# A four-layer mixture kernel on one core: output weights folded into the values' weights, key sums from columns of ones, centred router weights, scores with keys on partitions

**Profile.** The page is one execution under the profiler, slowest core; times in us unless marked ns, Lnnn a source line. Parts: engine busy times, 40 slices in busy tenths (PEclk is TensorE's granted clock), DMA queues, the critical chain, the costliest instruction groups (busy, mean ns, idle before and its releaser), DMA issues.

```text
span 2082.0 us, 32807 instructions
## 1 busy us (share of the span) xinstructions
PE 1885.0 (91%) x11942; PEld 1683.8 (81%) x11942; DVE 1579.9 (76%) x4165; ACT 1091.3 (52%) x1890; POOL 651.0 (31%) x872
## 2 busy tenths in 40 slices
PE   5888978999999999999579995889999769999996
PEld 4677867998989998898469984779989659999995
DVE  5665637999999999999758874678988736666663
ACT  4554544556656666655456643444544235555552
POOL 3333200123333343334513322123444412322332
PEclk9999989999999999999789997989999679999998
DMA  5545331012212112110234413213322212332210
GB/s 173 175 159 189 135 108 61 21 52 70 84 60 76 55 57 86 55 64 24 88 100 133 134 56 112 72 61 103 95 64 62 75 59 65 100 100 74 67 55 19
DMA packets 132344, 176.86 MB, mean 85 GB/s; under 512 B 11470, under 2 KB 115541, under 8 KB 132056
## 3 DMA queue, kind: packets, MB, share of 16 engines
q1 hardware_dynamic: 121432, 159.74, 24.0%
q0 software_dynamic: 10752, 15.04, 2.2%
HBM read 113.19 MB, written 76.41 MB: 91 GB/s over the span
## 4 chain that ended last, share of the span: by engine, by line
PE 71%; DVE 17%; DMA 4%; issue 4%; ACT 2%; POOL 1%; SPq 1%; POOLq 0%; DVEq 0%; ACTq 0%
PE ps L362 63%; PE ps L386 5%; DVE bst L1346 3%; DMA xa<-in_x 2%; PE ps L657 2%; DVE xl L1360 1%; DVE xl L1365 1%; DVE fl L1534 1%; DVE kl L1371 1%; DVE f1l L1418 1%; DVE xl L1568 1%; POOL d_p L2131 1%; SPq L2259 1%; DVE pay L1654 1%; DVE hl L1434 0%
## 5 line engine op out<-in xcount | busy, mean ns | idle before, releaser
L362 PE MATMUL ps<-wslotA,fh 128*128 128x256 f32 x1792 | 327.5, 283 | 0.0
L362 PEld LDWEIGHTS ps<-wslotA,fh 128*128 128x128 f32 x1792 | 284.1, 191 | 6.8 <-DVE fl L1534 0.2
L1534 DVE TENSOR_TENSOR fl<-fF,fh 128x512 fp32r<-128x512 f32 x320 | 214.7, 684 | 92.7 <-ACT fF L1016 92.7
L2126 POOL TENSOR_TENSOR smalls<-smalls,powers 128x4 f32<-128x4 f32 x104 | 41.2, 396 | 714.0 <-DVE smalls L1349 713.9
L362 PE MATMUL ps<-wslotA,fl 128*128 128x256 f32 x896 | 253.4, 283 | 0.0
L362 PE MATMUL ps<-x2h,wslotA 128*128 128x512 f32 x512 | 181.4, 406 | 0.0
L362 PEld LDWEIGHTS ps<-wslotA,fl 128*128 128x128 f32 x896 | 171.3, 191 | 0.0
L1015 ACT ACTIVATE fh<-ps,b1e 128x512 fp32r<-128x512 f32 x128 | 88.3, 690 | 148.5 <-PE ps L362 146.3
L2131 POOL DMA_INDIRECT d_p<-pay,sut x128 | 137.5, 1074 | 65.1 <-issue 38.5
L362 PE MATMUL ps<-wslotB,fh 128*128 128x256 f32 x768 | 139.8, 283 | 0.0
L362 PE MATMUL ps<-eh,wslotB 128*128 128x512 f32 x384 | 126.6, 396 | 4.1 <-DVE el L1732 4.1
(11 more groups left out here) (349 smaller groups left out, 5424.4 us busy)
## 6 DMA issues: line engine op xcount, KB each, us to landing
stage<-in_w SPq DMA_DIRECT2D x16, 1024.0 KB, 5.7
d_p<-pay SPq DMA_DIRECT2D x24, 528.0 KB, 5.3
pay<-d_p SPq DMA_DIRECT2D x24, 528.0 KB, 3.8
xa<-in_x SPq DMA_DIRECT2D x16, 512.0 KB, 6.3
d_h<-hh SPq DMA_DIRECT2D x16, 512.0 KB, 4.6
d_h<-hl SPq DMA_DIRECT2D x16, 512.0 KB, 2.7
xl<-in_x SPq DMA_DIRECT2D x16, 512.0 KB, 3.9
hh<-d_h SPq DMA_DIRECT2D x16, 512.0 KB, 5.3
```

The source lines that it names most:

```text
L362: return pe.matmul(o, a, b, start=start, stop=stop, skip_group_check=True)
L1534: ve.tensor_tensor(fl[n % 2][:, half(k)], fF[n % 2][:, half(k)], f32(fh[n % 2][:, half(k)]), ALU.subtract).then_inc(S["low"], 1)
L2126: last(po.tensor_tensor(t[:, 8:12], mv_of(t)[:, :, 1], eps, ALU.add))
```

**Timings so far.**

| what | value |
|---|---|
| median of 3 runs | 2090.1 us (2085.8 to 2090.33) |
| the profiled execution's own time | 2084.03 us |
| its span | 2082.0 us |
| TensorE (PE) busy | 1885.0 us, 91% |
| its weight loads (PEld) busy | 1683.8 us, 81% |
| VectorE (DVE) busy | 1579.9 us, 76% |
| ScalarE (ACT) busy | 1091.3 us, 52% |
| GpSimd (POOL) busy | 651.0 us, 31% |
| chain that ended last | PE 71%, DVE 17%, DMA 4%, issue 4% |
| mean granted TensorE clock | 0.942 of full speed |

**Reference program.**

```python
# layer 0 attention (window of 16 tokens before the own one)
scores = einsum('bsh,bswh->bsw', x, k_win) * h ** (-0.5)
scores = where(valid[None], scores, -inf)
attn_out = einsum('bsw,bswh->bsh', softmax(scores, axis=-1), k_win)
x1 = layernorm(x + attn_out, g1, be1)
...
# layer 0 router; the second router is the same on xt @ wg
tokens = layernorm(tokens, ln_gamma, ln_beta)
logits = tokens @ gate_weight.T
top1 = argmax(logits, axis=-1)
...
# layer 1 attention (linear)
q, k, v = split(einsum('bnd,ed->bne', x, W_qkv), 3, axis=-1)
q = relu(q) + EPS
k = relu(k) + EPS
kv = einsum('bnd,bne->bde', k, v)
z = 1.0 / (einsum('bnd,bd->bn', q, k.sum(axis=1)) + EPS)
attn = einsum('bnd,bde,bn->bne', q, kv, z)
out = einsum('bne,fe->bnf', attn, W_out) + b_out
```

**Change tried.** Five things are done. (1) In the window attention the scores are computed with keys on partitions (128 keys by 144 queries), so their exponentials serve as the weights of the next product without a transpose; a fixed bound of -16 in the exponent takes the place of the row's maximum; the row sums come from a column of ones beside the values, whose tiles are 258 wide; and the product goes to two units of PSUM instead of one. (2) W_out is multiplied into the values' rows of W_qkv once, ahead of the linear attention, instead of into the state of each batch. (3) The sums over keys come from two columns of ones beside the values, instead of from matmuls of their own. (4) The router's weights are centred over the features once, so that the logits are made from the unnormalised tokens and scaled by the reciprocal deviation afterwards. (5) Buffers and semaphores follow. The core of the diff:

```diff
+        kvl = [tile("kvl0", 9, R), tile("kvl1", 10, R)]
+        kvh = [at(f"kvh{i}", TILES_AT + 11 * PAGE + i * 4 * 1032, 1028, R) for i in range(2)]
...
                 evacuated("XT", g)
                 ps = unit("SC", g)
-                q, before = xT[g % 2], xT[(g - 1) % 2]
-                for c in range(2):
-                    b = before[:, c * 512 + 480:c * 512 + 512] if g % 2 else q[:, c * 512:c * 512 + 32]
-                    mm(ps[:, 0:32], q[:, c * 512:c * 512 + 128], b, c == 0, c == 1)
-                for c in range(2):
-                    mm(ps[:, 32:160], q[:, c * 512:c * 512 + 128], q[:, c * 512:c * 512 + 128], False, c == 1)
-                for i in range(1, 4):
+                q, before = xT[g % 2], xT[(g - 1) % 2 if g % 2 else 0]
+                for i in range(4):
+                    n = 144 if i < 3 else 128
                     for c in range(2):
                         o = c * 512 + i * 128
-                        t = mm(ps[:, i * 256:i * 256 + 160], q[:, o:o + 128], q[:, o - 32:o + 128], c == 0 and i == 2, c == 1)
+                        mm(ps[:, i * 256:i * 256 + n], q[:, o:o + 128], q[:, o:o + n], c == 0 and i % 2 == 0, c == 1)
+                for c in range(2):
+                    t = mm(ps[:, 896:912], before[:, c * 512 + 384:c * 512 + 512], q[:, c * 512:c * 512 + 16], False, c == 1)
                 t.then_inc(S["sc"], 1)
 
-            def p_t(g):
+            def attend(g):
                 pe.wait_ge(S["ex"], g + 1)
-                ps = unit("PT", g)
+                pe.wait_ge(S["halo"], g // 2 + 1)
+                x, p = xl[g % 4], sc[g % 2]
+                units = [unit("AV", g, k) for k in range(2)]
                 for i in range(4):
-                    pe.transpose(ps[:, i * 128:(i + 1) * 128], sc[:, i * 160 + 32:i * 160 + 160], ident)
-                    t = pe.transpose(ps[0:32, 512 + i * 128:512 + (i + 1) * 128], sc[:, i * 160:i * 160 + 32], ident)
-                t.then_inc(S["pt"], 1)
-
-            def attend(g):
-                evacuated("PT", g)
-                pe.wait_ge(S["halo"], g + 1)
-                ps = unit("AV", g)
-                for i in range(4):
-                    mm(ps[:, i * 256:(i + 1) * 256], pT[:, i * 128:(i + 1) * 128], xl[g % 4][:, i * 256:(i + 1) * 256],
-                       i % 2 == 0, i == 0 and g % 2 == 0)
+                    mm(units[i // 2][:, half(i % 2, 258)], p[:, i * 144:i * 144 + 128], x[:, i * 258:i * 258 + 258],
+                       True, i == 0 and g % 2 == 0)
                 for i in range(0 if g % 2 else 1, 4):
-                    t = mm(ps[:, i * 256:(i + 1) * 256], pT[0:32, 512 + i * 128:512 + (i + 1) * 128], halo_t[:, i, :],
-                           False, True)
-                t.then_inc(S["av"], 1)
+                    o = (i - 1) % 4 * 144 + 128
+                    rows_ = x[:, (i - 1) * 258:i * 258] if i else halo_t
+                    t = mm(units[i // 2][0:16, half(i % 2, 258)], p[:, o:o + 16], rows_, False, True)
+                    if i % 2:
+                        t.then_inc(S["av"], 1)
 
...
+
+            def router_weights():
+                pe.wait_ge(S["rw"], 1)
+                ps = unit("RW")
+                for c in range(2):
+                    t = mm(ps[:, 0:24], onesf, w24[:, c, :], c == 0, c == 1)
+                t.then_inc(S["rwp"], 1)
+
+            def t_t(which, g):
+                pe.wait_ge(S["tn"], 16 * which + g + 1)
+                ps, pv = unit("TT", which, g), pay_v[(24 * which + g) % 3]
+                for c in range(2):
+                    for i in range(4):
+                        t = pe.transpose(ps[:, c * 512 + i * 128:c * 512 + i * 128 + 128],
+                                         pv[:, i, c * 128:(c + 1) * 128], ident)
+                    t.then_inc(S["tT"], 1)
 
             def logits(which, g, x, w8):
                 evacuated("TT", which, g)
                 if g == 0:
-                    pe.wait_ge(S["late"], 80)
+                    evacuated("RW")
...
+                if g == 0 and k == 0:
+                    evacuated("VW")
...
-                    pe.wait_ge(S["kvfc"], g // 2)
-                hv, lv = v3(kvh[k], 2, 512), v3(kvl[k], 2, 512)
+                    pe.wait_ge(S["kw"], g // 2)
+                hv, lv = v3(kvh[k], 2, 514), v3(kvl[k], 2, 512)
                 for i in range(2):
                     first, end = n % 4 == 0 and i == 0, n % 4 == 3 and i == 1
                     for c in range(2):
-                        q = slice(256 + c * 128, 256 + c * 128 + 128)
-                        three(acc[:, c * 256:(c + 1) * 256], [(hv[:, i, q], lv[:, i, q], hv[:, i, 0:256], lv[:, i, 0:256])],
-                              first and c == 0, end)
-                    for c in range(2):
-                        q = slice(c * 128, c * 128 + 128)
-                        o = acc[:, 512 + 2 * c:514 + 2 * c]
-                        mm(o, hv[:, i, q], oner, first and c == 0, False)
-                        t = mm(o, lv[:, i, q], oner, False, end)
+                        q, o = slice(c * 128, c * 128 + 128), acc[:, half(c, 258)]
+                        mm(o, hv[:, i, q], hv[:, i, 256:514], first, False)
+                        mm(o[:, 0:256], hv[:, i, q], lv[:, i, 256:512], False, False)
+                        t = mm(o, lv[:, i, q], hv[:, i, 256:514], False, end)
                 t.then_inc(S["kva"], 1)
 
-            def state_out(bt):
-                pe.wait_ge(S["kvfc"], bt + 1)
-                if bt == 0:
-                    pe.wait_ge(S["wout"], 16)
-                mm256(unit("KVO", bt), v3(kvf[:, 0:512], 2, 256), wout_v).then_inc(S["kvo"], 1)
+            def values_folded():
+                pe.wait_ge(S["wout"], 32)
+                mm256(unit("VW"), wv_v, wout_v).then_inc(S["vw"], 1)
 
...
-                if s + 2 in GROUPS:
-                    p_t(s + 2)
...
-                    t_t(0, s - 2, tk)
+                    t_t(0, s - 2)
...
-                if s - 1 in PAIRS:
-                    state_out(s - 1)
-                if s in PAIRS:
                     keys(2 * s, 1)
...
+                u, q = ring.of("SC", g), sc[g % 2][:, 0:576]
+                act.wait_ge(u.free, u.before + 1)
+                act.activation(q, q, ACT.Exp, bias=bound, scale=1.0 / 16.0).then_inc(S["ex"], 1)
...
+                copy(v3(kvh[k], 2, 514)[:, :, 0:512], v3(kvF[k], 2, 512)).then_inc(S["kvh"], 1)
+
+            def values_folded():
+                act.wait_ge(S["vw"], 1)
+                copy(wq_h[:, :, 512:768], two(ring.of("VW").ap)).then_inc(S["vwh"], 1)
...
-                act.wait_ge(S["kvfc"], bt + 1)
-                copy(kw_h[bt % 2][:, :, 256:258], v3(kvf[:, 512:516], 2, 2)).then_inc(S["kwh"], 1)
-                act.wait_ge(S["kvo"], bt + 1)
-                copy(kw_h[bt % 2][:, :, 0:256], two(ring.of("KVO", bt).ap)).then_inc(S["kwh"], 1)
+                act.wait_ge(S["kva"], 4 * (bt + 1))
+                copy(kw_h[bt % 2], v3(acc, 2, 512)[:, :, 0:258]).then_inc(S["kwh"], 1)
 
...
-                if s in PAIRS:
-                    state_copy(s)
...
+                    ve.wait_ge(S["late"], 80)
+                    ve.memset(onesf, 1.0)
+                    for c in range(2):
+                        ve.tensor_scalar(w24[:, c, 0:8], gwT[:, c, :], lng_c[:, c:c + 1], None, ALU.mult)
+                        ve.tensor_copy(w24[:, c, 8:16], wgT[:, c, :])
+                        t = ve.tensor_scalar(w24[:, c, 16:24], gwT[:, c, :], lnb_c[:, c:c + 1], None, ALU.mult)
+                    t.then_inc(S["rw"], 1)
...
+                    u = ring.of("RW")
+                    ve.wait_ge(S["rwp"], 1)
+                    for c in range(2):
+                        ve.scalar_tensor_tensor(gwT[:, c, :], u.ap[:, 0:8], -1.0 / 256, w24[:, c, 0:8], ALU.mult, ALU.add)
+                        ve.scalar_tensor_tensor(wgT[:, c, :], u.ap[:, 8:16], -1.0 / 256, w24[:, c, 8:16], ALU.mult, ALU.add)
+                    ve.tensor_copy(s2r, u.ap[:, 16:24]).then_inc(u.free, 1)
...
+                if g % 2 == 0:
+                    ve.wait_ge(S["xn"], g + 1)
+                    if g:
+                        ve.wait_ge(S["av"], 2 * g)
+                    ve.tensor_copy(halo_t, xl[g % 4][:, 774:1032]).then_inc(S["halo"], 1)
...
-                scv, psv = v3(sc[:, 0:640], 4, 160), v3(u.ap, 4, 256)[:, :, 0:160]
                 ve.wait_ge(S["sc"], g + 1)
-                if g:
-                    ve.wait_ge(S["pt"], g)
-                n0 = 0 if g % 2 else 1
-                if n0:
-                    ve.tensor_tensor(scv[:, 0, :], psv[:, 0, :], bandm[:, 1, :], ALU.add)
-                ve.tensor_tensor(scv[:, n0:4, :], psv[:, n0:4, :],
-                                 bandm[:, 0, :].unsqueeze(1).to_broadcast([128, 4 - n0, 160]), ALU.add).then_inc(u.free, 1)
-                s = sat_at(g)
-                ve.wait_ge(u.free, u.before + 1)
-                last(ve.tensor_reduce(s[:, 0:4], scv, AX.X, ALU.max))
```

(155 more changed lines are left out.)

94 lines of the change are left out of this document (32 added, 62 removed), and 4 rows, old and new, of the table S.

**Forecast.** TensorE was taken to bound both stretches until VectorE takes over; 55 us gained in layer 1's attention and 30 less about 5 us in layer 0's groups, together 80 us, gave 2010 us, range 1975 to 2045.

**Outcome.** The kernel now needs 2.6% less time.

The changed kernel takes 2034.2 us (median of 4 runs, 2030.0 to 2037.1) where the kernel before takes 2090.2 us beside it: a ratio of 0.9735 with a 95% interval of 0.9717 to 0.9752, 56 us less. The forecast was 2010 us with a range of 1975 to 2045.

A forecast was written before the change was run, and what follows sets the result against it.

The forecast's parts named there:

- the sums of keys: Layer 1's attention: 256 two-column matmuls go from TensorE, 31.9 + 26.1 us, each holding the engine for over 200 ns.
- the output weights: Layer 1's attention: seven of eight products of the state with the output weights go from TensorE, 7/8 of 18.3 us.
- layer 0's transposes: Layer 0's groups: the transposes of the probabilities go from TensorE, 14.9 + 14.8 us.
- VectorE as the limit: Layer 1's attention: VectorE keeps about 262 us against TensorE's 249, so the stretch takes about 295 us.
- The normalisation's worth: Layer 1's attention: VectorE loses the normalisation ahead of the router, about 64 x 406 ns or 26 us.
- the new wait: Layer 0's groups: attention holds two of three ring units until VectorE has scaled them, costing about 5 us.
- The wait for normalised tokens: Layer 0's groups: TensorE need not wait for normalised tokens; no separate size given.
- The strongest case for slower: Layer 0's groups: VectorE comes late to two ring units, 6 us in 16 steps, 96 us, about 2101 us; slower 0.04.

**Why the prediction was right, and where its sum was not.**

The kernel became faster by 56 us, 2090.2 to 2034.2 us, inside the range of 1975 to 2045 us and 24 us short of the forecast gain of 80 (55 in layer 1's attention, 25 in layer 0's groups). Direction and main place were right; the terms for the sums of keys, the output weights and layer 0's transposes were too large, and layer 0 gave nothing in its steady part.

**The main cause.** The gain is TensorE's work on the state of layer 1's linear attention, taken out of its program. Between the first values and the last router product that stretch went from 389.2 to 343.6 us, 45.6 of the 54 us between the two profiles. With its state computed as before (matmuls of their own for the sums of keys, a product with the output weights for each batch) and all the rest of the change kept, the kernel took 2072.8 us, 38.6 us more. With only the sums of keys put back it took 2062.7 us: the stretch grew by 33.9 us. So the 256 matmuls of two columns were the largest single part, and the folded output weights gave about 7 us more (384.3 against 377.5 us, by difference), where 16 us had been forecast.

**Layer 1: right mechanism, sizes too large.** The forecast was 55 us: TensorE down by 74 us, then VectorE as the limit. It was 45.6 us: TensorE's busy time in the stretch fell by 55.5 us and its idle time rose by 9.9. From first values to last router product, before and after:

```profile
core 0: us, PE busy (x) PEld busy (x) DVE busy (x) ACT busy (x) POOL busy (x), PEclk, DMA share, GB/s
1277.60:1666.80 389.20, 356.07 (x2366) 323.06 (x2365) 313.08 (x999) 177.90 (x298) 135.35 (x163) 0.89 0.25 77
```

```profile
1269.70:1613.30 343.60, 300.59 (x2045) 269.42 (x2044) 291.22 (x927) 170.45 (x274) 137.58 (x163) 0.93 0.28 87
```

The step that failed is the price of the sums, taken as 31.9 + 26.1 us from the durations in the trace. Those durations overlap. The starts of before show it (start us, us; in the kernel before, at full clock):

```profile
1439.61 0.17 PE L362 MATMUL ps<-oner,kvh 128*128 128x2 f32 x1
1439.64 0.25 PE L362 MATMUL ps<-oner,kvl 128*128 128x2 f32 x1
1439.75 0.25 PE L362 MATMUL ps<-oner,kvh 128*128 128x2 f32 x1
1439.86 0.25 PE L362 MATMUL ps<-oner,kvl 128*128 128x2 f32 x1
1439.97 0.36 PE L362 MATMUL ps<-kvh 128*128 128x256 f32 x1
```

The first two stand 0.03 us apart and the next ones 0.11 us, where each is listed with 0.17 to 0.25 us. The call of the state in which they stand took 2.24 us by starts (1438.89 to 1441.13); one of the changed kernel took 1.52 us (1426.73 to 1428.25). All 32 calls add to 80.2 us before and 52.7 us after: 27.5 us, not 58. The Trainium skill says in "TensorE: Matmul & The Clock Gate", section "Back-to-back issue gap", that in a stream of weight loads and matmuls the spacing is set by both, pipelined. The starts here agree that the two overlap: pairs stand 0.11 us apart, where the weight load of 128 x 128 is listed with 0.21 us on average. What the durations gave too much was partly made up by the granted clock: in the stretch it rose from 0.89 to 0.93 of full, and with the sums put back it was 0.89. That VectorE would be the limit at 262 us was too sharp. That figure came from a window of 350 us, and the stretch is 389.2 us long; in the whole of it VectorE was busy 313.1 us before and 291.2 us after, of 343.6, beside TensorE's 300.6, and neither is full. TensorE's waits name a part of the rest, VectorE's computing of the state's low part (us in all, times, longest; 1247 to 1622 us, around the stretch of layer 1):

```profile
PE ps L369 <- DVE small L1809: 28.2, 7, 11.1
```

Before the change that wait was 9.1 us. What moving it would give was not tried.

**The normalisation's worth depends on what else limits.** It was taken off VectorE's time at 26 us in layer 1, as count times mean; VectorE's busy time there fell by 21.9 us. With the old form of the state, dropping the normalisation gave only about 4.9 us (389.2 to 384.3); with the new one it gave 16.9 us (360.5 to 343.6). Of these 16.9 us, 10.3 are idle time of TensorE and 6.6 busy time at a clock of 0.91 in place of 0.93. So with the new state VectorE's work holds TensorE up.

**Layer 0: 25 us forecast, none in the steady part.** The groups' steady part took 579.1 us before and 579.2 us after; only the filling of the pipeline became 6.6 us shorter. Two steps failed. First, the transposes of the probabilities were priced at 14.9 + 14.8 us, again by durations that overlap. In the kernel before (start us, us):

```profile
610.49 0.27 PE L603 MATMUL ps<-ident,sc 128*128 128x128 f32 x1
610.60 0.27 PE L604 MATMUL ps<-ident,sc 128*32 128x128 f32 x1
610.71 0.27 PE L603 MATMUL ps<-ident,sc 128*128 128x128 f32 x1
```

Eight of them stand 0.11 us apart, 0.87 us a step and 14 us in all. Second, the new wait was allowed about 5 us. The window attention now fills two of the three units of the PSUM ring, and TensorE's next feed-forward product takes the first of them, so TensorE stands until VectorE has scaled the attention; VectorE comes to that only behind 9.5 us of other work that begins when the gates' products end. The kernel before shows no such wait. This was seen as a risk for the right reason, but its size decided: 11.6 us in eleven steps, 1.05 us each, about as much as TensorE's busy time lost (559.4 to 549.1 us in 579). The wait for normalised tokens, which the forecast let go, gave nothing either: it was 11.4 us, nearly all of it once at the end of the groups, and there TensorE now waits once for 13.3 us for the copy of the transposed tokens. With VectorE's scaling moved ahead of two subtractions and begun on the first half of the products, so that the unit comes free sooner, the wait fell to 3.3 us, the step from 43.88 to 43.14 us, and the kernel took 2026.8 us. That the loop of gates, VectorE's chain and ring unit sets the step, and not VectorE's total work, was shown twice more: with the normalisation put back ahead of the scaling the wait was 24.4 us and the groups took 601.6 us, and with the same work behind the scaling 11.6 us and 585.6 us.

**What hid this.** In layer 0 two parts of the change met. The window attention's new form brought the wait, and the router's lost normalisation shortened it: without that part the groups take 22 us more than before (601.6 against 579.1 us). About 13 of these are the longer wait (24.4 against 11.6 us); most of the others lie in steps in which the granted clock fell to half, 46.5 to 47.8 us long where steps at full clock took 45.0 to 45.1. The sum of the two looks like nothing happening, although VectorE is busy 30 us less there. No run put the window attention's old form back alone.

**The other side.** The strongest case for slower had VectorE late by 6 us in each step, 2101 us. It was late by 1.05 us. In one step read closely, VectorE began the scaling 0.7 us after the products it scales had ended (611.8 and 611.1 us).

**What to carry to other kernels.**

Price the removal of small matmuls by the distance between their starts, not by their durations: here the durations of 0.2 to 0.3 us stood for 0.11 us. Where a result takes more buffers of a ring than before, follow the ring's order to the next taker and read what the freeing engine does between its input and the freeing; here 1.6 us of work on that stretch cost 1.2 us of each step at full clock, and the same work behind it 0.1 us, and 6.4 us once at the end of the stage. When a stretch shows no change although two engines are less busy, look for a new wait of the size of what was saved.

**What the runs showed of the hardware.**

A TensorE that the trace lists as busy did not hold its clock. With the 256 matmuls of two columns in the state, the granted clock was 0.94 and 0.91 of full in two stretches of 50 us in which TensorE was busy 49.4 and 49.9 us; in the same 50 us of the kernel without them it was full at 47.7 and 46.2 us busy. One of the falls, with the 6 us ahead of it, in which products of 512 columns, routers' products of 8 columns and a call of the state with its two-column matmuls follow each other:

```profile
1429.00:1435.00 6.00, 6.00 (x42) 5.47 (x42) 5.26 (x18) 4.25 (x8) 5.40 (x6) 1.00 0.51 138
1436.00:1438.50 2.50, 2.50 (x8) 2.11 (x8) 1.72 (x3) 1.06 (x1) 0.00 (x0) 0.50 0.00 0
```

The low level is half of the full one, 1.2 of 2.4 GHz: products of 512 columns start 0.43 us apart at 0.50 (1394.49, 1394.92 and 1395.35 us) and 0.23 us apart at full clock (1414.51, 1414.74 and 1414.97 us). With the routers' normalisation put back instead, without those matmuls, the clock fell in layer 0 too, there after TensorE had stood for 2.0 us. Which instructions ahead of each fall brought it about was not settled.
